# A gated cross-attention and mixture-of-experts block on one core: expert weights split during attention through DRAM, expert outputs scattered to their tokens

## The chip, the cores and the metric

The kernel runs on one core of a Trainium2 chip. The core has a matrix engine (PE; its weight loads are shown apart as PEld), a vector engine (DVE), an activation engine (ACT), GpSimd (POOL) and a sync engine (SP). SP, ACT and POOL issue DMAs; the DMAs of all three run on the same 16 DMA engines. The metric is the device time of one execution in microseconds, as the median of several runs.

## The reference

What is computed, cut to what matters:

```
x = x + tanh(g_xattn) * xattn(layernorm(x), ctx, ctx, w_q, w_k, w_v, w_o)   # x: 2048 x 256, ctx: 1601 x 256, 16 heads of 16
x = x + tanh(g_ffn)   * ffn(layernorm(x), ...)

def ffn(x):
    scores = sigmoid(x @ gate_w.T)                    # 64 experts, biased scores pick 4 of 8 groups, then 8 experts per token
    topk_w = 2.5 * chosen scores / their sum
    routed = sum over the 8 chosen experts e of topk_w * (silu(x @ Wg[e].T) * (x @ Wu[e].T)) @ Wd[e].T   # inner width 176
    shared = (silu(x @ Sg.T) * (x @ Su.T)) @ Sd.T     # inner width 352
    return routed + shared
```

## The kernel before, in words

Tokens are handled in 16 tiles of 128 (`TT`), the queries in 4 blocks of 512 (`NB`). Matrix products of the feed-forward part split each operand into a bf16 high half and a bf16 low half (the rest), so a weight of 1216 float columns (`WALL`) becomes 2432 bf16 columns (`WSPLIT`). The order of the work is written by hand, one program per engine, with semaphores between them. The stages are:

1. **Preparation** (0 to about 131 us): SP loads the inputs (lines 282 to 289), PE, ACT and DVE make keys, values and queries with POOL's help (`second_split`, `third_split`, lines 377 and 381). POOL's last operation of it is the all-reduce of line 390.
2. **Attention** (131 to 593 us): 208 steps on PE, each a score product (`scores`) and a value product (`attend`), with the exponential on ACT (line 580). From the second query block on, PE also does at fixed steps (`AT_OUT`, `AT_TURN`, `AT_ROUTE`, `AT_RANK`) the output projection, transposition, routing product and ranks of the four tiles of the block before; DVE does `residual`, `h2_parts`, `choose`, `place` and `weigh` for them. POOL splits each normalised row in two halves (`rows`, lines 398 and 400) and copies it with eight indirect DMAs (`scatter`, line 406) into `dispatch_rows`, one region per expert, one row per token and choice.
3. **Routing and the shared expert** (593 to about 733 us): the last four tiles (`LAST`), the two halves of the shared expert for all 16 tiles (`shared`, `hidden`), and the tables of tiles per expert (`TAB`). POOL loads each expert's float weights (line 416, `load_w`), lets a casting DMA make the high half (line 419, `first_part`) and subtracts for the low half (line 422, `second_part`).
4. **Experts** (about 733 to 1147 us): tiles of 128 rows, four per turn of the loops (`U`), 42 turns. PE transposes (line 947, `t1`), multiplies by gate and up (`gu`), transposes the hidden values (line 850, `t2`) and multiplies by down (`dn`). ACT does SiLU (616), evacuates (620, 626) and issues the store of the tile's result to `expert_rows` (628). DVE evacuates and splits (1392, 1272, 1398, 1400). SP loads the tiles' rows (`load`, line 310) and zeroes the row tiles behind the last row of each expert (`pad`, line 303), the first two groups of four ahead of the first load, the rest inside the loop. Addresses come from tables in SBUF by register loads (`registers`, line 272). POOL goes on splitting weights, with eight slots in `KT`.
5. **The end** (1147 to 1320 us): for each token tile, POOL gathers the eight result rows of each token with eight indirect DMAs (line 494), DVE multiplies each by its weight and adds it (line 1427), and SP stores the result (335).

Of the kernel before, what the change touches and what calls it, by code (L numbers as in the profile page):

```python
# [5 lines left out]
def flamingo_gated_block(  # L6
# [56 lines left out]
    dispatch = nc.dram_tensor("dispatch_rows", (E * REGION + P, 2 * D), bf16).ap()  # L63
# [3 lines left out]
    expert_out = nc.dram_tensor("expert_rows", (U * STEPS_MAX * P, D), f32).ap()  # L67

    ctx = ExitStack()
    with ctx:  # L70
# [9 lines left out]
        VA = sb("VA", [P, KC * NH * 32], f32)  # L80
        PR = sb("PR", [P, 3 * 4 * QB], f32)
        ACC = sb("ACC", [P, TT, D], f32)
        SCR = sb("SCR", [P, 3584], f32)
# [11 lines left out]
        zrow = sb("zrow", [P, 2 * D], bf16)  # L95
# [3 lines left out]
        turn = sb("turn", [P, 1 + NSLOT], f32)  # L99
# [15 lines left out]
        G8 = sb("G8", [P, E], f32)  # L115
# [11 lines left out]
        WK = sb("WK", [P, TT, K8], f32)  # L127
# [14 lines left out]
        VAv = VA[:, :].rearrange("p (c h d) -> p c h d", c=KC, h=NH)  # L142
# [9 lines left out]
        def h2T_cols(i):  # L152
# [20 lines left out]
        CHOSEN = NM[:, 0:TT // 2, :].rearrange("p t (u k) -> p (t u) k", k=K8)  # L173
        IDX2 = NM[:, TT // 2:TT, :].bitcast(u32).rearrange("p t (u k) -> p (t u) k", k=K8)
# [8 lines left out]
        XR = [SCR[:, 1536 + D * j:1536 + D * (j + 1)].bitcast(bf16) for j in range(4)]  # L183
        TABF = SCR[0:1, 0:5 * NTAB]
        CTB = EX[0:E, :].bitcast(bf16)
        DELTA = POS[:, :]
        A8 = SCR[:, 2560:3072]
        PX = SCR[:, 3072:3584]


# [7 lines left out]
        STG = [KT[:, (NSLOT + j) * WSPLIT:(NSLOT + j + 1) * WSPLIT].bitcast(f32) for j in range(2)] \  # L198
            + [VA[:, 4224 + WALL * j:4224 + WALL * (j + 1)] for j in range(2)]

        SW = [PR[:, (WSPLIT // 2) * s:(WSPLIT // 2) * (s + 1)].bitcast(bf16) for s in range(2)]

        RING = QT[:, 0:2 * 2 * K8 * D].bitcast(f32).rearrange("p (k n) -> p k n", k=2 * K8)

        XG = [VA[:, D * j:D * (j + 1)].bitcast(bf16) for j in range(2)] \
# [1271 lines left out]
```

## Time and profile before

| | us |
|---|---|
| median of 3 runs | 1318.55 (1313.54 to 1325.85) |
| the profiled execution, its own time | 1321.42 |
| its span in the profile | 1319.8 |
| PE busy | 1007.8 (76% of the span) |
| DVE busy | 819.7 (62%) |
| ACT busy | 710.2 (54%) |
| POOL busy | 555.7 (42%) |
| mean granted clock of PE | 0.889 |

The span runs from the first to the last instruction. The busy shares are means over stages with different limits, so the stages have to be read one by one; a row of a stage gives each engine's busy time, the granted clock of PE as a share of full speed, and the share of time in which the DMA engines were busy.

### The profile page before, as it was taken

To read this page: it belongs to the slowest core of one execution; us is meant where nothing else is said; L and a number is where in the kernel's file an instruction comes from. 1 tells how busy PE (TensorE), PEld (TensorE's weight loads), DVE (VectorE), ACT (ScalarE), POOL (GpSimd) and SP (SyncE) were. 2 spreads that over 40 slices of the span, in tenths; PEclk is the share of its full clock that TensorE was granted. 3 is DMA by queue.
4 is the path that set the end of the run, shared out by engine and by line. 5 is a ranking of instruction groups with operands and counts; after the bars stand their busy time and mean duration, and the time that the engine had idled before them with its cause. 6 is when DMAs were issued, how large, how long until landed. Compare 5 with 4: busy or idle time off the path is not lost.

```text
span 1319.8 us, 25928 instructions
## 1 busy us (share of the span) xinstructions
PE 1007.8 (76%) x7287; PEld 517.5 (39%) x7288; DVE 819.7 (62%) x2330; ACT 710.2 (54%) x1125; POOL 555.7 (42%) x601
## 2 busy tenths in 40 slices
PE   5785999999999999995567788897899999700000
PEld 2464111223232222324345566675677777500000
DVE  3887031378768776885898545564566666755575
ACT  3454899888988888880222344453455555400000
POOL 2033000013313431336575165366666256177776
PEclk8978899999999999997788899997999999955555
DMA  4070000001101110115543599899999789344443
GB/s 156 1 259 2 1 1 1 1 21 45 44 21 37 54 39 21 45 50 164 135 123 110 151 286 290 259 277 263 250 278 262 200 234 252 94 114 114 116 113 110
DMA packets 103266, 164.78 MB, mean 125 GB/s; under 512 B 13344, under 2 KB 77600, under 8 KB 103072
## 3 DMA queue, kind: packets, MB, share of 16 engines
q0 software_dynamic: 31296, 95.22, 27.1%
q1 hardware_dynamic: 47712, 46.71, 11.2%
q10 hardware_dynamic: 24192, 22.03, 4.8%
q8 instruction: 34, 0.56, 0.2%
q14 instruction: 32, 0.26, 0.1%
HBM read 85.56 MB, written 57.80 MB: 109 GB/s over the span
## 4 chain that ended last, share of the span: by engine, by line
PE 55%; DVE 13%; issue 9%; DMA 9%; POOL 6%; ACT 4%; SPq 3%; POOLq 0%; ACTq 0%; DVEq 0%
PE SP L657 25%; PE PVB L657 14%; PE M L657 9%; POOL QT L494 4%; DMA QT<-expert_rows,NM 4%; ACT PR L580 3%; PE PVB L850 2%; PE SP L947 2%; POOL KT L422 2%; DMA VA<-dispatch_rows 2%; PE SP L719 1%; DVE ACC L1427 1%; SPq L272 1%; DMA dispatch_rows<-zrow 1%; DMA KT<-KT 1%
## 5 line engine op out<-in xcount | busy, mean ns | idle before, releaser
L580 ACT ACTIVATE PR<-SP 128x1024 f32<-128x1024 f32 (+1 forms) x416 | 405.8, 1021 | 65.5 <-PE SP L657 60.1
L657 PE MATMUL SP<-QT,KT 98*128 98x512 bf16 (+1 forms) x832 | 240.5, 388 | 11.4 <-issue 8.1
L657 PE MATMUL PVB<-PR,VA 128*32 128x512 f32 (+1 forms) x1664 | 222.7, 607 | 0.1
L406 POOL DMA_INDIRECT dispatch_rows<-SCR,IDX x128 | 126.7, 990 | 223.7 <-DVE IDX L1224 189.2
L657 PE MATMUL SP<-KT,VA 128*128 x1026 | 187.4, 320 | 11.1 <-POOL KT L422 9.9
L494 POOL DMA_INDIRECT QT<-expert_rows,NM x128 | 126.0, 984 | 67.4 <-issue 31.1
L1272 DVE TENSOR_TENSOR SP<-VA,SP 128x176 f32<-128x176 f32 x202 | 69.7, 345 | 133.3 <-ACT VA L616 115.6
L657 PEld LDWEIGHTS SP<-QT,KT 98*128 98x128 bf16 (+1 forms) x832 | 52.9, 100 | 253.8 <-ACT PR L580 230.6
L616 ACT ACTIVATE VA<-SP 128x176 f32<-128x176 f32 x170 | 54.0, 318 | 170.9 <-PE SP L657 170.3
L657 PE MATMUL M<-KT,VA 88*128 x1008 | 144.5, 278 | 0.0
L657 PEld LDWEIGHTS SP<-KT,VA 128*128 128x128 bf16 x1026 | 96.8, 99 | 49.8 <-issue 14.2
L620 ACT ACTIVATE VA<-PVB 88x512 bf16<-88x512 bf16 x169 | 100.2, 593 | 18.8 <-PE PVB L850 16.5
L1427 DVE SCALAR_TENSOR_TENSOR ACC<-QT,WK,ACC 128x256 f32<-128x256 f32 x128 | 62.2, 486 | 61.5 <-DMA QT<-expert_rows,NM 56.7
L657 PEld LDWEIGHTS M<-KT,VA 88*128 88x128 bf16 x1008 | 89.6, 99 | 16.2
L850 PE MATMUL PVB<-identb,VA 128*88 128x128 bf16 x804 | 79.3, 227 | 21.3 <-issue 21.2
L1392 DVE COPY VA<-SP 128x512 bf16<-128x512 bf16 x171 | 71.8, 420 | 36.4 <-PE SP L947 30.6
L422 POOL TENSOR_TENSOR KT<-KT 128x1216 bf16<-128x1216 f32 x32 | 79.7, 2491 | 21.9 <-DMA KT<-KT 21.5
L422 POOL TENSOR_TENSOR KT<-VA,KT 128x1216 bf16<-128x1216 f32 x32 | 79.8, 2494 | 20.6 <-DMA KT<-VA 20.1
L850 PEld LDWEIGHTS PVB<-identb,VA 128*88 128x88 bf16 x804 | 68.5, 125 | 49.0 <-issue 34.7
L1150 DVE COPY SCR<-PVB 128x512 f32<-128x512 f32 x16 | 11.1, 692 | 107.7 <-PE PVB L657 107.4
L398 POOL TENSOR_SCALAR SCR<-SCR 128x256 bf16<-128x256 f32 x12 | 10.6, 879 | 148.9 <-DVE SCR L1167 148.7
L657 PEld LDWEIGHTS PVB<-PR,VA 128*32 128x32 f32 (+1 forms) x1664 | 32.8, 108 | 89.3 <-issue 87.0
(251 smaller groups left out, 1407.5 us busy)
## 6 DMA issues: line engine op xcount, KB each, us to landing
KT<-in_w POOLq DMA_DIRECT2D x34, 608.0 KB, 6.3
VA<-in_w POOLq DMA_DIRECT2D x32, 608.0 KB, 6.5
expert_rows<-VA ACTq DMA_DIRECT2D x126, 128.0 KB, 5.2
VA<-dispatch_rows SPq DMA_DIRECT2D x86, 128.0 KB, 5.0
PR<-dispatch_rows SPq DMA_DIRECT2D x86, 128.0 KB, 5.4
KT<-VA POOLq DMA_DIRECT2D x32, 304.0 KB, 6.7
KT<-KT POOLq DMA_DIRECT2D x32, 304.0 KB, 7.3
dispatch_rows<-zrow SPq DMA_DIRECT2D x65, 128.0 KB, 3.7
```

What stands on the lines that cost most here:

```text
L406: eng.indirect_dma_start(out=dispatch, out_offset=bass.IndirectOffsetOnAxis(ap=IDX[:, i, k:k + 1], axis=0), in_=XR[i % 4], in_offset=None) ...
L422: eng.tensor_tensor(lo, STG[st], hi, ALU.subtract).then_inc(w_split, 1)
L494: eng.indirect_dma_start(out=RING[:, r, :], out_offset=None, in_=expert_out, in_offset=bass.IndirectOffsetOnAxis(ap=IDX2[:, i, k:k + 1], a ...
L580: eng.activation(PRv[0:r, n % 3, 2 * p:2 * p + 2, :], SP4[0:r, 1024 * p:1024 * p + 1024].rearrange("p (h q) -> p h q", h=2), ACT.Exp).then ...
L616: eng.activation(SIL[j], GUP[j][:, 0:IW], ACT.Silu).then_inc(e_sil, 1)
L620: eng.activation(HT[j][0:I2, :], HTP[j][0:I2, :], ACT.Copy).then_inc(e_te, 1)
L657: return eng.matmul(o, l, r, start=start, stop=stop, **kw)
L850: x = eng.transpose(HTP[j][0:I2, P * q:P * (q + 1)], HHL[j][:, q // 2, I2 * (q % 2):I2 * (q % 2 + 1)], identb[:, :])
L947: x = eng.transpose(XTP[j % 2][:, P * q:P * (q + 1)], XG[j][:, P * q:P * (q + 1)], identb[:, :])
L1272: return eng.tensor_tensor(up, SIL[j], up, ALU.mult)
L1392: eng.tensor_copy(XT[j], XTP[j]).then_inc(e_xt, 1)
L1427: eng.scalar_tensor_tensor(out=ACC[:, i, :], in0=RING[:, r, :], scalar=WK[:, i, k:k + 1], in1=ACC[:, i, :], op0=ALU.mult, op1=ALU.add).the ...
```

## The change

**Weights.** POOL issues six casting DMAs early in the preparation, which write the high half of all 66 weight sets (64 experts, 2 halves of the shared one) from `in_w` in DRAM to `weight_parts` in DRAM. SP then brings 264 parts (a quarter of a set: 304 float columns and the 304 bf16 columns of the high half) into four buffers, POOL subtracts (`low_half`), and SP stores the low half to `weight_parts`. `PARTS_BEFORE` says how many parts stand ahead of each token tile's scatter in POOL's program. In the expert stage SP loads whole split weights (608 KB) into the eight slots; POOL's loads, casts and subtractions there are gone.

**Rows.** A dispatched row is 284 floats wide (before 256 floats' worth): the two halves, eight weights, eight choice numbers, eight expert numbers, and the number of the token's result row. DVE makes the two halves (`row_parts`), which POOL did, and `weigh` runs for the last four tiles in the routing stage, where it ran in the end stage.

**Results.** DVE picks a tile's weight and destination by comparing expert numbers (`match`, one set of four small operations per turn), ACT applies the weight on evacuation and copies the picked values (`current`), POOL makes the destinations (`dest`) and scatters the result rows (`store`) so that a token's eight rows are contiguous. The end loads 16 slabs of 1 MB and sums eight rows each. ACT loads the tiles' rows, SP the weights. All 64 zero tiles are written ahead of the first row load, from `pad_rows` in DRAM. The zeroing of `expert_rows` is gone.

**Attention.** The value operand interleaves ones with the values of two heads (smaller `VA`); its products have the same shapes.

The core of the diff, first the constants and tensors:

```
-    NSTG = 4
-    NSLOT = 8
+    LEAD = 6
+    DW = D + 28
+    NPART = 4
+    PART = WALL // NPART
+    NSET = 4
...
+    slabs = nc.dram_tensor("expert_rows", ((S + P) * K8, D), f32).ap()
+    w_parts = nc.dram_tensor("weight_parts", (E + 2, P, WSPLIT), bf16).ap()
+    CASTS = [(E, E + 2)] + [(e, min(e + 13, E)) for e in range(0, E, 13)]
...
+        PARTS_BEFORE = (120, 134, 148, 162, 198, 212, 226, 240, 264, 264, 264, 264)
```

SP's program:

```
-            eng.dma_start(expert_out[T_MIN * P:, :].rearrange("(t p) n -> p t n", p=P),
...
+            def part_in(n):
+                (e, q), s = PARTS[n], n % NSET
+                if n >= NSET:
+                    eng.wait_ge(lo_stored[s], 16 * (n // NSET))
...
+                eng.dma_start(PF[s], w_in[e, :, PART * q:PART * (q + 1)]).then_inc(p_loaded[s], 16)
+                eng.dma_start(PH[s], w_parts[e, :, PART * q:PART * (q + 1)]).then_inc(p_loaded[s], 16)
+            def part_out(n):
+                (e, q), s = PARTS[n], n % NSET
+                eng.wait_ge(pool_lo, n + 1)
+                eng.dma_start(w_parts[e, :, WALL + PART * q:WALL + PART * (q + 1)], PH[s]).then_inc(lo_stored[s], 16)
+            for n in range(len(PARTS)):
+                if n >= NSET - 1:
+                    part_out(n - (NSET - 1))
+                part_in(n)
...
+            eng.wait_ge(pe_qk, 2 * NB * NG * KC)
+            for s in range(2):
+                eng.dma_start(SW[s], w_parts[E + s, :, :]).then_inc(sh_loaded[s], 16)
+            for e in range(NSLOT):
+                eng.dma_start(KT[:, e * WSPLIT:(e + 1) * WSPLIT], w_parts[e, :, :]).then_inc(w_loaded[e], 16)
+            eng.wait_ge(dve_pad, 1)
+            for e4 in range(E // U):
+                first = registers(eng, TAB[0:1, PADR.start + e4 * U:PADR.start + (e4 + 1) * U], E * REGION - P)
                 for j in range(U):
+                    eng.dma_start(dispatch[ds(first[j], P), :], pad_rows[(e4 * U + j) % 8, :, :]).then_inc(padded[e4 * U // 8], 16)
...
+            for i in range(TT):
+                eng.dma_start(SLAB[i], slabs[P * K8 * i:P * K8 * (i + 1), :].rearrange("(p k) n -> p (k n)", k=K8))\
+                   .then_inc(slab_loaded[i], 16)
```

POOL's program:

```
+            eng.wait_ge(x_loaded, 16)
+            for g, (a, b) in enumerate(CASTS):
+                eng.dma_start(w_parts[a:b, :, 0:WALL], w_in[a:b, :, :]).then_inc(hi_cast[g], 16)
...
+            def low_half(n):
+                s = n % NSET
+                eng.wait_ge(p_loaded[s], 32 * (n // NSET + 1))
+                eng.tensor_tensor(PH[s], PF[s], PH[s], ALU.subtract).then_inc(pool_lo, 1)
...
+            def store(evacuated, j):
...
+                eng.indirect_dma_start(out=slabs, out_offset=bass.IndirectOffsetOnAxis(ap=DEST[j], axis=0),
+                                       in_=YB[j], in_offset=None).then_inc(y_stored[j], 16)
```

ACT's program:

```
-                eng.dma_start(expert_out[ds(t * P, P), :], YB[j]).then_inc(y_stored[j], 16)
+                eng.activation(YB[j], YP[j % 2], ACT.Copy, scale=CUR[:, j, 0:1]).then_inc(e_ye, 1)
...
+            for g in range(E // 8):
+                eng.wait_ge(padded[g], 16 * 8)
+            first = registers(eng, TAB[0:1, RT.start:RT.start + U], E * REGION + (SPARES - 1) * P)
...
+                first = registers(eng, TAB[0:1, ds(i * U + (RT.start + 2 * U), U)], E * REGION + (SPARES - 1) * P)
...
+                    load_next(i, j, first[j])
+                current(i + 1, i * U + U)
```

DVE's program:

```
+            def row_parts(i, h2):
+                if i >= 4:
+                    eng.wait_ge(scattered[i % 4], 16 * K8 * (i // 4))
+                xr = XRB[i % 4]
+                link(eng.tensor_copy(xr[:, 0:D], h2))
+                link(eng.tensor_tensor(xr[:, D:2 * D], h2, xr[:, 0:D], ALU.subtract))
...
+                weigh(i, SCOL[j])
...
+            def match(t, loaded, before, links):
+                for j in range(U):
+                    eng.wait_ge(xg_loaded[j], loaded)
...
+                eng.tensor_reduce(SLAB_SUM[i % 2], SLAB[i].rearrange("p (k n) -> p n k", k=K8), AX.X, ALU.add).then_inc(dve_slab, 1)
+                eng.wait_ge(dve_slab, i + 1)
+                eng.tensor_tensor(ACC[:, i, :], ACC[:, i, :], SLAB_SUM[i % 2], ALU.add).then_inc(dve_out, 1)
```

Three places show how the instructions move. On POOL, around the scatter of token tile 0, before (`SCR` holds the row parts, `IDX` the row numbers):

```order
L390 ISA shmax<-shmax 128x1 [waits dve_top]
L398 ISA
L398 TENSOR_SCALAR SCR<-SCR 128x256 [waits dve_h2]
L400 TENSOR_TENSOR SCR<-SCR 128x256 [waits pool_xr]
L406 DMA dispatch_rows<-SCR,IDX 139392x512 [waits dve_idx,pool_xr]
L406 DMA dispatch_rows<-SCR,IDX 139392x512 x7
```

And the same place of the change (`WST` holds the part buffers), after 119 more subtractions:

```order
L491 TENSOR_TENSOR WST<-WST 128x304 [waits p_loaded3]
L479 IOTA SCR 128x8
L480 IOTA SCR 128x1
L485 DMA dispatch_rows<-SCR,IDX 140800x284 [waits dve_meta,pool_token]
L485 DMA dispatch_rows<-SCR,IDX 140800x284 x7
L491 TENSOR_TENSOR WST<-WST 128x304 [waits p_loaded0]
```

The scatter now stands behind 120 subtractions, and the splitting of rows is gone from POOL. On SP, from the last part to the first group of zero tiles of the change (before, only lines 303 and 272 stood here, for two groups, and the loads of line 310 came next):

```order
L350 DMA weight_parts<-WST 128x304 [waits pool_lo] x3
L363 DMA KT<-weight_parts 128x2432 [waits lo_stored3,lo_stored2,pe_qk,lo_stored1,lo_stored0]
L363 DMA KT<-weight_parts 128x2432
L365 DMA KT<-weight_parts 128x2432 x8
L297 TENSOR_LOAD WST [waits dve_pad]
L297 ISA x8
L372 ISA
L372 DMA dispatch_rows<-pad_rows 16x2272
```

The last two rows come four times in a group, and there are 16 such groups, one behind the other. On ACT, the start of a turn of the expert loop, before:

```order
L642 ISA
L615 REGISTER_ALU [waits e_h]
L616 ACTIVATE VA<-SP 128x176 [waits e_gu]
L619 REGISTER_ALU [waits tiles_done]
L620 ACTIVATE VA<-PVB 88x512 [waits e_t2]
```

And of the change:

```order
L718 ISA
L297 TENSOR_LOAD WST
L297 ISA x8
L721 REGISTER_ALU
L655 REGISTER_ALU [waits e_h]
L656 ACTIVATE VA<-SP 128x176 [waits e_gu]
L659 REGISTER_ALU [waits tiles_done]
L660 ACTIVATE VA<-PVB 88x512 [waits e_t2]
```

A register load of four addresses now stands ahead of the turn's first SiLU.

## Rows read from the trace of the kernel before

**Rows 1.** Busy time by stage: us, busy (instructions) per engine, PE clock, DMA share, GB/s

```profile
131.00:593.00 462.00, 457.15 (x2688) 114.42 (x2688) 276.07 (x856) 407.11 (x429) 106.36 (x115) 0.99 0.08 26
264.00:594.00 330.00, 326.84 (x1960) 88.05 (x1952) 250.06 (x814) 288.87 (x308) 105.72 (x114) 1.00 0.11 38
593.00:733.00 140.00, 88.33 (x589) 61.24 (x589) 107.32 (x325) 29.48 (x70) 83.36 (x80) 0.81 0.46 133
733.00:1151.00 418.00, 372.32 (x3398) 284.16 (x3398) 243.09 (x687) 214.49 (x508) 211.67 (x221) 0.96 0.87 242
1151.00:1320.00 169.00, 0.00 (x0) 0.00 (x0) 102.70 (x215) 0.00 (x0) 125.64 (x128) 0.50 0.40 112
```

**Rows 2.** Groups of POOL instructions: busy us, mean ns; then idle us before them

```profile
L377 POOL TENSOR_TENSOR SCR<-SCR 128x256 f32<-128x256 f32 x5 | 3.3, 666 | 12.6 <-issue 6.8 <-ACT SCR L550 5.8
L406 POOL DMA_INDIRECT dispatch_rows<-SCR,IDX x128 | 126.7, 990 | 223.7 <-DVE IDX L1224 189.2
```

**Rows 3.** DMA issues, some of one stretch: count, KB each, us to landing

```profile
dispatch_rows<-zrow SPq DMA_DIRECT2D x12, 128.0 KB, 1.7
out<-ACC SPq DMA_DIRECT2D x16, 128.0 KB, 2.5
PR<-dispatch_rows SPq DMA_DIRECT2D x32, 128.0 KB, 3.1
VA<-dispatch_rows SPq DMA_DIRECT2D x86, 128.0 KB, 5.0
expert_rows<-zrow SPq DMA_DIRECT2D x1, 8192.0 KB, 26.8
```

**Rows 4.** Timeline of SP's queue at the start: start us, duration us, instruction

```profile
1.39 0.42 SPq L283 DMA_DIRECT2D PR<-in_wkv  x1
1.86 0.42 SPq L284 DMA_DIRECT2D PR<-in_wq  x1
```

**Rows 5.** Timeline of POOL: two all-reduces of the preparation, first scatter

```profile
67.23 0.40 POOL L370 PARTITION_ALL_REDUCE knall<-kmax  x1 [59.15 <-DVE kmax L1078]
...
126.73 0.38 POOL L390 PARTITION_ALL_REDUCE shmax<-shmax  x1 [5.77 <-issue]
...
288.84 1.31 POOL L406 DMA_INDIRECT dispatch_rows<-SCR,IDX  x1 [26.79 <-DVE IDX L1224]
```

**Rows 6.** Timeline of the routing stage, POOL and DVE

```profile
617.76 0.33 DVE L1272 TENSOR_TENSOR SP<-VA,SP 128x176 f32<-128x176 f32 x1
...
626.84 2.48 POOL L422 TENSOR_TENSOR KT<-VA,KT 128x1216 bf16<-128x1216 f32 x1 [2.61 <-DMA KT<-VA]
626.86 2.75 DVE L1314 TENSOR_TENSOR QT<-QT 128x256 bf16<-128x256 f32 x1
...
634.22 0.43 DVE L1314 TENSOR_TENSOR QT<-QT 128x256 bf16<-128x256 f32 x1
```

**Rows 7.** Groups of DVE instructions in 250 to 590 us: busy us, mean ns, idle

```profile
L1214 DVE TENSOR_REDUCE MK<-SCR 128x64 bf16<-128x512 f32 x12 | 12.9, 1071 | 0.4
L1223 DVE TENSOR_REDUCE W<-SCR 128x8 f32<-128x512 f32 x12 | 8.2, 686 | 0.4
```

**Rows 8.** Timeline of the start of the expert stage

```profile
718.91 6.49 SPq L303 DMA_DIRECT2D dispatch_rows<-zrow  x8
733.24 1.93 SPq L303 DMA_DIRECT2D dispatch_rows<-zrow  x4
733.33 1.03 PE L947 MATMUL SP<-identb,VA 128*128 128x128 bf16 x8 [2.43 <-issue]
736.91 0.96 SPq L310 DMA_DIRECT2D VA<-dispatch_rows  x2
```

**Rows 9.** Timeline of a late turn of the expert loop, and of its last evacuation

```profile
1130.98 0.41 PE L850 MATMUL PVB<-identb,VA 128*88 128x128 bf16 x4 [0.21 <-issue]
1139.62 0.32 ACT L616 ACTIVATE VA<-SP 128x176 f32<-128x176 f32 x1 [0.93 <-PE SP L657]
1139.63 0.42 PE L850 MATMUL PVB<-identb,VA 128*88 128x128 bf16 x4 [0.23 <-issue]
...
1146.92 0.38 ACT L626 ACTIVATE PR<-M 128x256 f32<-128x256 f32 x1
```

More of the change, by code:

```diff
@@ L215, in flamingo_gated_block @@
+        o += 2 * IW
+        HT = [VA[:, o + 256 * j:o + 256 * (j + 1)].bitcast(bf16) for j in range(2)]
+        TAB = WST[0:1, 0:5 * NTAB].bitcast(i32)
+        PACK = WST[0:1, 5 * NTAB:6 * NTAB].bitcast(i32)
         XTP = [BANKS[j][:, 0:256].bitcast(bf16) for j in range(2)]
@@ L305, in load @@
-            def load(t4, first_time=False):
-                first = registers(eng, TAB[0:1, ds(t4 * U + RT.start, U)], E * REGION)
-                for j in range(U):
-                    if not first_time:
-                        eng.wait_ge(e_t1, t4 * U + (j + 1 - U))
-                    eng.dma_start(XG[j], dispatch[ds(first[j], P), :]).then_inc(xg_loaded[j], 16)
-            eng.wait_ge(dve_pad, 1)
-            pad(0)
-            pad(1)
-            eng.wait_ge(rest_zero, 16)
-            eng.wait_ge(dummy_zero, 16)
@@ new lines, in part_out @@
+            def part_out(n):
[6 more added lines that the diff above has]
+                part_in(n)
+            for n in range(len(PARTS) - (NSET - 1), len(PARTS)):
+                part_out(n)
+            for s in range(NSET):
+                eng.wait_ge(lo_stored[s], 16 * parts_of(s))
@@ new lines, in _ @@
+            eng.wait_ge(dve_tab, 1)
+            for j in range(NSLOT):
+                w_next(0, j, j + LEAD >= NSLOT)
+            with eng.Fori(1, E // NSLOT - 1) as i:
+                for j in range(NSLOT):
+                    w_next(i, j)
+            for j in range(NSLOT):
+                w_next(E // NSLOT - 1, j, j + LEAD < NSLOT)
+            n = eng.value_load(TAB[0:1, COUNT], min_val=T_MIN // U, max_val=STEPS_MAX)
+            for j in range(U):
+                eng.wait_ge(y_stored[j], n * 16)
@@ new lines, in _ @@
+            eng.nop().then_inc(sp_tail, 1)
+            eng.wait_ge(e_gu, n * U + 3)
+            eng.nop().then_inc(sp_tail, 1)
+            eng.wait_ge(e_cur, n + 1)
+            for i in range(TT):
+                eng.dma_start(SLAB[i], slabs[P * K8 * i:P * K8 * (i + 1), :].rearrange("(p k) n -> p (k n)", k=K8))\
+                   .then_inc(slab_loaded[i], 16)
+            for i in range(0, TT, 2):
+                eng.wait_ge(dve_out, i + 2)
+                eng.dma_start(out[P * i:P * (i + 2), :].rearrange("(t p) n -> p t n", p=P), ACC[:, i:i + 2, :]).then_inc(out_done, 16)
@@ L481, in _ @@
[L481 to L495 removed]
+                                           in_=xr, in_offset=None).then_inc(scattered[i % 4], 16)
@@ new lines, in _ @@
+            eng.wait_ge(dve_rows, 1)
+            n = eng.value_load(TAB[0:1, COUNT], min_val=T_MIN // U, max_val=STEPS_MAX)
+            for j in range(U):
+                dest(0, j, first_time=True)
+                eng.wait_ge(e_dest, j + 1)
+                if j >= 1:
+                    store(j, j - 1)
+            with eng.Fori(1, n) as i:
+                for j in range(U):
+                    dest(i, j)
+                    eng.wait_ge(e_dest, i * U + (j + 1))
+                    store(i * U + j, (j - 1) % U)
@@ L634, in _ @@
             ht_evac(0, 0)
+            for j in range(2, U):
+                eng.wait_ge(e_t1, j + 1)
+                load(first[j], j)
             n = eng.value_load(TAB[0:1, COUNT], min_val=T_MIN // U, max_val=STEPS_MAX)
+            first = registers(eng, TAB[0:1, RT.start + 2 * U:RT.start + 3 * U], E * REGION + (SPARES - 1) * P)
             for t in range(U):
```

402 lines of the change are left out of this document (202 added, 200 removed).

## The prediction

> **What bounds the kernel now.** I read the busy time by stage first, then the chain of waits stage by stage, then timelines where a wait ends last. Attention is PE's: 457 us busy of 462 at full clock [rows 1]. In the routing stage DVE is busiest, and from 617.76 us on, where it first takes up the shared expert's hidden values, it has little idle time [rows 1, 6]. In the expert stage the DMA engines are busy 0.87 of the time with PE at 372 of 418 us: weights, casts and rows together hold it in the first half, PE in the second, where a turn of four tiles takes 1139.63 - 1130.98 = 8.65 us [rows 1, 9]. The 42 turns took 1147.3 (last evacuation's end) - 733.3 (first transposition) = 414 us, a mean of 9.86. The end is 172.5 us of the span (1319.8 - 1147.3) in which PE stands still and POOL issues 128 gathers [rows 1, 9].
>
> All sums are made against the span of the profiled execution, 1319.8 us; that execution took 1321.4, the median is 1318.55, so a span S stands for a median of about S - 1.2.
>
> **The end: -87.** Removed: the 172.5 us. Put in: the last tile's scatter (about 0.3 wait + 0.99 issue [rows 2] + 2.4 to 2.8 landing, taken as 2.4 near the 2.5 of an HBM store [rows 3]) 3.7; SP's wake 0.5; a first slab of 1 MB, at 8.4 MB in 26.8 us = 313 GB/s [rows 3] 3.4 + 2 fixed = 5.4; then 16 slabs, at the slower of transfer and DVE. Transfer is 16.8 MB / 313 GB/s = 54 us, 3.35 a slab. DVE's sum of 2048 inputs is not in the trace. Its bounds are two reductions of 512 inputs: contiguous 0.686 us, strided 1.071 us [rows 7]. Less 0.06 fixed, times four, that is 2.6 or 4.1 us. The slab's view is strided, so I take 4.1, plus 0.35 for the addition and 0.1 for links: 16 x 4.55 = 73. Last store 0.35 + 2.5. Sum 85.4. At the other bound the transfer decides, 54 to 57, 17 less.
>
> **Start of the expert stage: +60.** Before, two groups of zero tiles go ahead of the first row load. Now SP issues all 16 groups first and ACT waits for all. A group is a register load of four (736.91 - 733.24 - 1.93 = 1.74) and four DMAs (1.93) [rows 8]: 16 x 3.67 = 58.7. Bounds: 4 x 0.12 an issue if the merged 16-row form is cheap, 35; the x8 row with its register load, (6.49 + 1.8) x 8 = 66. I take the row nearest, 58.7. Then the last lands (1.7 [rows 3]), ACT's register load 1.8, one issue 0.4 and a landing of 2.1. Before, 717.1 (end of the table SP waits for; 718.91 less 1.8) to 733.3 was 16.2. Now 1.8 is within the first group: 58.7 + 1.7 + 1.8 + 0.4 + 2.1 = 64.7, so +48.5. On top, the routing stage's DVE work: `weigh` for four tiles, each 2 x 0.69 for its 512-wide operations and 7 links and five short ones, 2.7, so 10.8; `row_parts` for four, 0.3 + 0.43 + links, 3.3; less two POOL collisions that vanish, 2.75 and another of about the same (a DVE subtraction that takes 0.43 alone took 2.75 beside POOL's 2.48 [rows 6]), 5. Net +9. POOL's scatters there are hidden by the zero tiles. With 3 for small stalls in attention, the first transposition moves from 733.3 to about 794.
>
> **The expert loop: -16.** Gone are the casts (66 x 304 KB through the DMA engines) and POOL's 2.5 us subtractions. What is left per tile is rows in, rows out and 236 KB of weights, so PE should set the pace: 42 x 8.65 = 363. What the loop gains in work: ACT issues a row load in place of a store (same size), `current` 0.2, and the register load of 1.74 ahead of the turn's first SiLU. That SiLU starts 0.93 us after ACT's last work [rows 9], and behind it come DVE's three splits, then PE's `t2`. So I take 0.5 of the 1.9 as exposed. DVE's `match` (four operations of 0.16 to 0.2, 0.8) waits for the fourth row tile of the next turn, issued about 3.3 us before DVE comes there; such a load lands in 3.1 us late in the loop (the x32 row) and in 5.0 over the whole of it [rows 3], 3.1 being the case once the casts are gone; 0.2 exposed. 42 x 0.7 = 29, start 5: 398 against 414. Bounds 363 and, at the old mean 9.86 + 0.5, 435.
>
> **Attention: +3.** PE's own work is unchanged. The question is whether the 264 low halves are ready. POOL begins them after the all-reduce at 126.73 + 0.4 [rows 5]. SP pays three issues a part, 0.42 + 0.05 each [rows 4], 1.4; and a buffer waits for its store, where two parts take the store's landing L + 1.0 (two load issues): L is 1.7 (SBUF to DRAM, 128 KB) to 2.5 [rows 3], so T = 1.4 to 1.75 us a part. I take 1.5. POOL's subtraction of 304 columns is near the 256-wide 0.666 [rows 2], 0.76, and not the limit. A scatter holds POOL for 8 x 1.28 = 10.2 (0.99 and about 0.3 between two; 128 of the like fill the end's 169 us [rows 1, 2]); in it four buffers fill, which POOL clears at 0.9 each. So the last part is ready at 127 + 264 T + 8 (13.8 - 4 T) = 237 + 232 T: 585 for 1.5. Two round trips (15) later the shared weights are in, 600; they are needed about 4 us before 617.76 [rows 6]. Scatter 0, idle for its indices until 288.84 before [rows 5], now starts at 127 + 120 T = 307, but DVE needs it only four tiles later. So the work is covered up to T = 1.6; each 0.1 above costs 23 us of PE's time.
>
> The Trainium skill ("SBUF — State Buffer", The DMA setup-cost knee) gives every DMA about 2 us plus bytes at 436 GB/s. For 78 KB that is 2.2, so T = 1.6 as an estimate from that page, the very edge. By it the sum would be 10 us higher. Rows 3's 1.7 is below that page's fixed cost, and the trace decides for the shorter.
>
> **Sum.** 1319.8 + 3 + 9 + 48.5 - 16 - 87 = 1277 of span, 1276 as a median.
>
> **Rivals.** (a) *Low halves late*: T = 1.75 gives 643, weights at 658 against 613: +45, 1321; T = 1.9 gives 678, +80, 1356, slower than before. It decides from T = 1.8 on. For it: L of 2.5 in rows 3, casts that share the DMA engines until about 147 us (41 MB at 313 GB/s from 16 us), waits I did not count. Against: the 1.7. 20%. (b) *DVE and POOL collide in attention.* POOL's subtraction would run half the time (0.76 of 1.5), and DVE has some 276 operations with two SBUF inputs for twelve tiles. A mean wait of 0.5 x 0.38 = 0.19 is 52 us on DVE, which is busy 250 of 330 there [rows 1]. It fits in the sum but not at each place where PE waits for DVE; half exposed is +25, 1301. 8%. The collision of rows 6 is this mechanism. The Trainium skill ("SBUF — State Buffer", SBUF: two separate sides) has it as a port pair shared by the two, locked for a whole instruction; by that rule, the trace agrees, 2.75 against 0.43. (c) *The casts hold POOL in the preparation*: no issue of 1664 rows is in the trace. If POOL writes 128 rows in at most the 0.99 of an indirect DMA [rows 2], 8448 take up to 65 us. They begin when x has landed, some 16 us in, and the all-reduce is due at 67.23 [rows 5]: up to +14, or with a wait for room in the queue +45, 1291 to 1321. 8%. (d) *The loop waits for rows*: if the row tiles land in 5 us as in the crowded first half, `match` holds DVE 1.7 us a turn, 42 x 1.0 more: 1319. 7%. (e) The forecast, 57%, with its own range 1235 to 1303 (reduction -17, zero tiles -24, loop from -35 to +20).
>
> **Chances.** This kernel can be told from no change at about 1%. Faster by over 1% (below 1305): nearly all of (e), 0.56; of (a) 0.03, (b) 0.05, (c) 0.04, (d) 0.02: 0.70. Within 1%: (a) 0.08, (b) 0.02, (c) 0.03, (d) 0.03, 0.16. Slower: 0.14, nearly all (a). For eight in ten, 1230 to 1335.
>
> **What would show it.** The last `low_half` of POOL ends near 585 and PE runs without gaps to 593; beyond 610, rival (a). PE's routing products in attention waiting for DVE: (b). POOL's first all-reduce later than 67: (c). SP's zero-tile groups last near 59 us, first row transposition near 794. Turns of 9.3 us, with the gap at the turn's start; gaps at DVE's `match`: (d). Slab sums of 4.1 us each, 73 us in all. I am wrong most if the part rate is above 1.6 us, or if the turns do not come near PE's pace.

## The result, and the profile after

The changed kernel takes 1399.3 us (median of 4 runs, 1392.0 to 1404.3) against 1319.9 of the kernel before on the same chip: a ratio of 1.060, 95% interval 1.053 to 1.067. It is slower by 6%, and outside the predicted range (1230 to 1335). The profiled execution took 1398.7 us with a span of 1396.5.

The changed kernel by stages, to be read against [rows 1] (start:end, length, busy time of PE, PEld, DVE, ACT, POOL with the number of instructions, granted clock, DMA share, GB/s):

```profile
137.00:627.00 490.00, 466.48 (x2688) 115.61 (x2688) 312.64 (x879) 408.37 (x429) 266.35 (x334) 0.97 0.67 183
627.00:762.00 135.00, 79.26 (x515) 54.46 (x516) 96.33 (x323) 25.62 (x63) 68.66 (x78) 0.80 0.35 129
762.00:836.00 74.00, 9.84 (x84) 6.92 (x81) 10.11 (x39) 3.97 (x9) 0.00 (x0) 0.58 0.47 134
836.00:1323.00 487.00, 406.40 (x3390) 285.67 (x3390) 271.07 (x853) 220.20 (x550) 211.45 (x336) 0.97 0.54 168
1323.00:1397.00 74.00, 0.00 (x0) 0.00 (x0) 62.91 (x32) 0.00 (x0) 0.57 (x1) 0.53 0.64 258
```

PE has 24 us of gaps in attention, where it had 5; it stands still from 774 to 834 us; and in the expert stage it is busy 406 of 487 us. Only the end went as it was meant to. Set beside the forecast:

| stretch of the span | before | forecast | after | miss |
|---|---|---|---|---|
| start to SP's register read for the zero tiles | 717.1 | 729.1 | 760.5 | +31 |
| from there to the first row transposition | 16.2 | 64.7 | 73.4 | +9 |
| first transposition to the last evacuation | 414 | 398 | 487.9 | +90 |
| last evacuation to the end | 172.5 | 85.4 | 74.7 | -11 |
| span | 1319.8 | 1277 | 1396.5 | +119 |

**The first 762 us.** GpSimd's low halves, and what PE waited for (us in total, times, longest) from 480 to 620:

```profile
L491 POOL TENSOR_TENSOR WST<-WST x264: 747/763/1305, 139.7 to 634.2; 128x304 bf16<-128x304 f32 x132
...
  DMA WST<-weight_parts: 204.5, 230
```
```profile
PE M L738 <- DVE SCR L1261: 17.4, 4, 11.5
```

One subtraction takes 0.76 us as forecast, but 230 of the 264 wait for their part. The last one starts at 634.2; 585 was forecast. The scatters stand among the parts and slide with them, DVE's `row_parts` waits for a scatter of four tiles back, and PE's router products wait for DVE:

```profile
538.25 0.71 DVE L1254 CAST SCR<-SCR 128x256 bf16<-128x256 f32 x1 [11.82 <-DMA dispatch_rows<-SCR,IDX]
```
```profile
DVE SCR L1254 <- DMA dispatch_rows<-SCR,IDX: 35.5, 5, 11.8
```

Attention begins 5.5 us late (first score product 137.57, before 132.03) and takes 29 us longer: its last value product ends at 627.0, before at 592.6. PE's waits for DVE are two thirds of that; for the rest its own products take longer, 466 us busy against 457, at a granted clock of 0.97 against 0.99 [rows 1]. The routing stage, from there to SP's register read, takes 133.5 us instead of 124.6. Together that is the 43 us by which the table's first line grew (12 forecast). In the routing stage, too, it is the late scatters: one of DVE's five waits for them, 9.7 us, falls there. PE waits for the shared weights only once, 1.35 us:

```profile
644.44 1.07 PE L738 MATMUL SP<-KT,QT 128*128 128x352 bf16 x6 [1.35 <-DMA KT<-weight_parts]
```

**Zero tiles.** SP's timeline, behind the last low half, and PE's first transpositions:

```profile
632.60 2.76 SPq L350 DMA_DIRECT2D weight_parts<-WST  x3
636.77 0.84 SPq L363 DMA_DIRECT2D KT<-weight_parts  x2
637.65 5.06 SPq L365 DMA_DIRECT2D KT<-weight_parts  x8
762.39 65.40 SPq L372 DMA_DIRECT2D dispatch_rows<-pad_rows  x64
```
```profile
833.93 1.18 PE L1027 MATMUL SP<-identb,VA 128*128 128x128 bf16 x8 [59.57 <-DMA VA<-dispatch_rows]
```

The row of 65.40 us leaves out the register read ahead of its first DMA, which begins at 760.5. From group to group it is 4.1 us (3.67 forecast): the four DMAs take 2.6 where the forecast had 1.93, the read 1.5 where it had 1.74. With a slower first group, the 16 take 67.3 us (58.7 forecast). The tail from the last issue to the transposition is 6.1 (6.0 forecast).

**The expert loop.** `match` starts once a turn. Its register operation shows the pitch: (1314.8 - 846.5) / 41 = 11.42 us. Before, 414 us made 9.86 for each of the 42 turns, and the forecast was 9.35:

```profile
L1488 DVE TENSOR_TENSOR QT<-VA,QT x43: 191/192/194, 835.9 to 1314.9; 128x32 f32<-128x32 f32 x43
L1488 DVEq FUSED_REGOPS  x42: 46/46/46, 846.5 to 1314.8; - x42
```

Who waited, in all (us in total, times, longest):

```profile
DVE QT L1488 <- DMA VA<-dispatch_rows: 81.3, 15, 62.0
ACT VA L656 <- DVE QT L1498: 93.1, 39, 4.6
ACT VA L656 <- issue: 59.5, 38, 1.9
```

The 62.0 is the one wait ahead of the loop, so DVE waits for rows only 14 times in 42 turns, 19.3 us together. The large sum is ACT's: its SiLU (line 656) waits for the end of `match` (line 1498) 93.1 us.

One turn on ACT's timeline, and `match` of the same turn on DVE's:

```profile
1151.40 0.34 ACTq L669 DMA_DIRECT2D VA<-dispatch_rows  x1
1151.87 0.21 ACT L682 ACTIVATE QT<-QT 128x8 f32<-128x8 f32 x1 [0.34 <-ACT QT L666]
1154.01 0.32 ACT L656 ACTIVATE VA<-SP 128x176 f32<-128x176 f32 x1 [1.93 <-issue]
1154.22 0.58 ACT L660 ACTIVATE VA<-PVB 88x512 bf16<-88x512 bf16 x1
1154.69 0.47 ACT L666 ACTIVATE QT<-M,QT 128x256 f32<-128x256 f32 x1
1157.19 0.34 ACTq L669 DMA_DIRECT2D VA<-dispatch_rows  x1
1157.65 0.32 ACT L656 ACTIVATE VA<-SP 128x176 f32<-128x176 f32 x1 [2.49 <-DVE QT L1498]
```
```profile
1156.04 0.19 DVE L1488 TENSOR_TENSOR QT<-VA,QT 128x32 f32<-128x32 f32 x1 [0.58 <-DMA VA<-dispatch_rows]
```

The fourth row load is issued at 1151.40 and `match` can start at 1156.04, 4.6 us later. ACT may not issue the first load of the next turn before `match` is done, because `match` reads the buffer which that load overwrites. So ACT stands still for 2.49 us in mid-turn, and the SiLU that is next in its program stands behind the load. The 1.93 us ahead of the turn's first SiLU is the register read. In the 28 turns in which DVE does not wait for rows, `match` comes late all the same. The read delays the SiLU, the SiLU DVE's three splits, and `match` stands behind them:

```profile
1313.31 0.32 ACT L656 ACTIVATE VA<-SP 128x176 f32<-128x176 f32 x1 [1.53 <-issue]
...
1316.00 0.34 ACTq L669 DMA_DIRECT2D VA<-dispatch_rows  x1
1316.47 0.32 ACT L656 ACTIVATE VA<-SP 128x176 f32<-128x176 f32 x1 [2.00 <-DVE QT L1498]
```

**The end.** DVE's first slab; 16 of them at a pitch of 3.96 us. The slabs arrive faster than that: from 1330 to 1365 the DMA engines move 423 GB/s, where the forecast had 313:

```profile
1330.49 3.59 DVE L1521 TENSOR_REDUCE SCR<-QT 128x256 f32<-128x2048 f32 x1 [8.46 <-DMA QT<-expert_rows]
1334.12 0.43 DVE L1523 TENSOR_TENSOR ACC<-ACC,SCR 128x256 f32<-128x256 f32 x1
```

### The profile page after: what moved, and what is told of

Read it like the earlier page. It is cut to its first block, busy times and chain, and to the rows that moved or that the text cites. A ratio compares the mean times of both kernels' runs of the same rounds, so it can differ in the third digit from the quotient of the medians.

```text
span 1396.5 us, 27689 instructions
## 1 busy us (share of the span) xinstructions
PE 1048.0 (75%) x7285; PEld 518.8 (37%) x7286; DVE 842.8 (60%) x2374; ACT 718.0 (51%) x1181; POOL 579.6 (42%) x813
## 4 chain that ended last, share of the span: by engine, by line
DMA 24%; DVE 19%; PE 17%; SPq 12%; issue 11%; POOL 9%; ACTq 5%; ACT 2%; DVEq 0%; POOLq 0%
DMA weight_parts<-WST 15%; POOL dispatch_rows L485 7%; PE SP L738 5%; PE M L738 5%; DMA VA<-dispatch_rows 4%; DVE SCR L1521 4%; SPq L345 3%; SPq L344 3%; DMA WST<-weight_parts 3%; SPq L372 3%; POOL WST L491 3%; ACTq L297 2%; PE PVB L931 2%; ACTq L669 2%; DVE SP L1363 2%
## 5 line engine op out<-in xcount | busy, mean ns | idle before, releaser
L491 POOL TENSOR_TENSOR WST<-WST 128x304 bf16<-128x304 f32 x264 | 206.6, 786 | 211.6 <-DMA WST<-weight_parts 204.5
L517 POOL DMA_INDIRECT expert_rows<-QT x168 | 172.3, 1025 | 219.9 <-ACT QT L666 157.7
L738 PE MATMUL SP<-KT,VA 128*128 (+1 forms) x1218 | 212.4, 314 | 48.9 <-DVE VA L1472 19.9
L656 ACT ACTIVATE VA<-SP 128x176 f32<-128x176 f32 x170 | 53.9, 317 | 218.5 <-DVE QT L1498 93.1
L738 PEld LDWEIGHTS SP<-KT,VA 128*128 128x128 bf16 (+1 forms) x1218 | 116.0, 99 | 96.7 <-issue 59.7
L738 PE MATMUL M<-KT,VA 88*128 x1008 | 149.9, 283 | 0.0
L1027 PE MATMUL SP<-identb,VA 128*128 128x128 bf16 x688 | 69.2, 224 | 59.6 <-DMA VA<-dispatch_rows 59.6
L931 PEld LDWEIGHTS PVB<-identb,VA 128*88 128x88 bf16 x804 | 62.5, 125 | 88.1 <-DVE VA L1480 78.4
L512 POOL TENSOR_SCALAR QT<-QT 128x1 uint32<-128x1 f32 x168 | 39.7, 237 | 131.6 <-ACT QT L682 126.9
L666 ACT ACTIVATE QT<-M,QT 128x256 f32<-128x256 f32 x168 | 79.0, 470 | 13.4 <-PE M L738 13.2
L1027 PEld LDWEIGHTS SP<-identb,VA 128*128 128x128 bf16 x688 | 55.0, 100 | 64.9 <-DMA VA<-dispatch_rows 60.0
```

Of the source, the lines that this page charges most:

```text
L491: eng.tensor_tensor(PH[s], PF[s], PH[s], ALU.subtract).then_inc(pool_lo, 1)
L517: eng.indirect_dma_start(out=slabs, out_offset=bass.IndirectOffsetOnAxis(ap=DEST[j], axis=0), in_=YB[j], in_offset=None).then_inc(y_stored ...
L666: eng.activation(YB[j], YP[j % 2], ACT.Copy, scale=CUR[:, j, 0:1]).then_inc(e_ye, 1)
L738: return eng.matmul(o, l, r, start=start, stop=stop, **kw)
L931: x = eng.transpose(HTP[j][0:I2, P * q:P * (q + 1)], HHL[j][:, q // 2, I2 * (q % 2):I2 * (q % 2 + 1)], identb[:, :])
L1027: x = eng.transpose(XTP[j % 2][:, P * q:P * (q + 1)], XGB[j][:, P * q:P * (q + 1)], identb[:, :])
```

## The experiments

Each is the changed kernel with one edit, unless it says more; differences are between medians, against 1399.3. The kernel before had medians of 1318 to 1322 beside them.

### The expert loop

**The register read later.** In ACT's loop the `registers` line moves:

```
             with eng.Fori(1, n) as i:
-                first = registers(...)
...
                     y_out(i * U + j, j, i * 16)
+                    if j == 0:
+                        first = registers(...)
                     load_next(i, j, first[j])
```

> In the expert loop ScalarE reads its four registers behind the first y evacuation of a turn instead of ahead of the first SiLU; nothing else is changed. Theory M (a ring sets the turn: the fourth row load of a turn is issued, lands 4.6 us later, VectorE's match takes 0.95 us, then ScalarE issues the first row load, and three tiles later the fourth one, 5.7 us): the read then lies under ScalarE's wait for match, the ring is not shortened, turns stay at 11.4 us and the time at 1399, within 10 us. Theory R (the register read of 1.9 us delays the SiLU and through it TensorE, every turn): turns fall by 1 to 1.9 us, the time by 40 to 80 us.

Measured: 1360.9 us, 38 less; ratio to before 1.031 (1.028 to 1.034). The pitch is (1277.3 - 842.0) / 41 = 10.62 us:

```profile
L1489 DVEq FUSED_REGOPS  x42: 46/46/46, 842.0 to 1277.3; - x42
```

Theory M in its pure form falls, since it gave the read no price. Theory R's 1 to 1.9 us is not quite reached either. The read had a price of 0.8 us in a turn. That it had it by pushing SiLU, splits and `match` back in the turns in which rows were there in time is how I read the timelines; no run separates these turns from the others.

**Row attributes copied.** DVE copies each row's 28 attribute columns, and `match` moves from the turn's first step to its third:

```
+            def attrs(j, loaded):
+                eng.wait_ge(xg_loaded[j], loaded)
+                eng.tensor_copy(ATT[:, j, :], XG[j][:, D:DW]).then_inc(e_att, 1)
...
                 eng.wait_ge(e_t1, i * U + (j + 5))
-                eng.wait_ge(e_match, i + 2)
+                eng.wait_ge(e_att, i * U + (j + 5))
```

> VectorE copies the 28 attribute columns of each row tile to a tile of their own as soon as it is loaded, and makes match from that tile in the third step of a turn; a row load waits for the copy of its own buffer, no longer for match. Theory M: the ring is cut. The turn falls from 11.4 us to 9.3 to 9.7 (8.65 of TensorE's pace and 0.5 to 1 of the register read), 42 turns give 70 to 90 us back: about 1320. Theory R: the register read stays where it is, so the turn stays above 10.5 and the time above 1360. Theory P (rows land late because the DMA engines are full, whatever waits for them): the first transposition of a tile would then wait for its rows, and the gain is below 30 us.

Measured: 1329.1 us, 70 less; ratio to before 1.0075 (1.0045 to 1.0104). Pitch (1245.8 - 846.1) / 41 = 9.75 us, at the upper edge of theory M's 9.3 to 9.7, and the gain is the lower end of its 70 to 90; R's turn above 10.5 falls:

```profile
L1492 DVEq FUSED_REGOPS  x42: 46/46/46, 846.1 to 1245.8; - x42
```

Inside the loop DVE no longer waits ahead of `match`, nor ACT for it. That row loads had to wait for `match` is what the loop lost most by, and full DMA engines (P) are not, since the same rows now arrive in time. The edit cuts the ring through the next rows' landing and takes `match` out of the way of the turn's SiLUs, both at once; how the 70 us divide between the two is not shown.

**Both.**

> The copied row attributes and the late register read together, on the expert loop alone. The attributes alone gave 9.75 us a turn, the late read alone 10.62, from 11.42. If the two costs add (theory A), the turn is near 8.95 and the time near 1295; if the late read only gained by shortening the same ring (theory M), it gives nothing more here, the turn stays at 9.7 and the time at 1329.

Measured: 1340.7 us, ratio to before 1.016 (1.009 to 1.023), 12 more than with the copied attributes alone; pitch (1261.0 - 852.2) / 41 = 9.97. Both theories missed: the late read costs here. PE's waits from 850 to 1245, first with the attributes alone, then with both:

```profile
PE PVB L933 <- issue: 24.4, 39, 0.9
PE PVB L933 <- DVE VA L1482: 2.1, 6, 0.5
```
```profile
PE PVB L934 <- DVE VA L1483: 21.7, 34, 0.8
PE PVB L934 <- issue: 13.6, 37, 0.7
```

At the turn's start the read delays a SiLU that PE hardly waits for; behind the first evacuation it delays the second SiLU, and PE then waits for the splits as well.

### The zero tiles

**On three queues.** SP issues groups 0 to 6, ACT 7 to 11 behind its last shared evacuation, POOL 12 to 15 behind its last scatter.

```
+        def pads(eng, groups):
+            eng.wait_ge(dve_pad, 1)
+            for e4 in groups:
+                first = registers(eng, ...)
+                for j in range(U):
+                    eng.dma_start(dispatch[ds(first[j], P), :], pad_rows[(e4 * U + j) % 8, :, :])...
```

> The 16 groups of four zero tiles are issued by SyncE (7), ScalarE (5, behind its last shared evacuation) and GpSimd (4, behind its last scatter) instead of all by SyncE. Theory I (the issue sets the 65.4 us: 4.09 us a group, register read and four DMAs): SyncE's 7 groups take 29 us, ScalarE's five begin near 771 and end near 792, so the row loads start near 795 instead of 831: -33 to -38 us, about 1363. Theory T (the transfers set it, 64 x 142 KB read and written): the last tile lands as late as before, within 8 us, and the time stays within 1%. A part of I that could fail: GpSimd's DMA issue of 128 rows may cost more than SyncE's; at 2 us a DMA its four groups take 40 us and the gain is 25.

Measured: 1354.8 us, 45 less; ratio to before 1.027 (1.023 to 1.030). The rows are of SP, ACT and POOL:

```profile
761.23 28.66 SPq L315 DMA_DIRECT2D dispatch_rows<-pad_rows  x28
```
```profile
770.63 19.18 ACTq L315 DMA_DIRECT2D dispatch_rows<-pad_rows  x20
```
```profile
761.68 2.18 POOL L315 DMA_DIRECT2D dispatch_rows<-pad_rows  x4 [2.76 <-issue]
...
772.69 2.17 POOL L315 DMA_DIRECT2D dispatch_rows<-pad_rows  x4 [1.39 <-issue]
```

ACT's first row load stands at 796.73 instead of 831.66: 35 us, as theory I said. The issue was the price and not the transfer, though with three issuers the tiles land later, SP's in 5.4 us (median) instead of 2.6. POOL is the quickest issuer here: its fourth group starts 11.0 us after its first, 3.7 a group, so the doubt about it falls. SP's and ACT's groups are 4.1 us apart; their rows leave out the first read, so dividing them by the groups gives too little. The other 10 us are not accounted for (the span of the profiled run is 44.6 below; the loop's pitch is 11.20 us instead of 11.42, which makes 9 of them, for no reason that was tested).

### Low halves, scatters, shared weights

**Scatters earlier.** `PARTS_BEFORE` alone:

```
-        PARTS_BEFORE = (120, 134, 148, 162, 198, 212, 226, 240, 264, 264, 264, 264)
+        PARTS_BEFORE = (99, 106, 116, 123, 147, 155, 166, 173, 195, 203, 212, 219)
```

> Only the numbers are changed that say after how many low halves each scatter comes: 99, 106, 116, 123, 147, 155, 166, 173, 195, 203, 212, 219 instead of 120 ... 264, so that every scatter stands near the time at which its indices are ready; 45 parts are left behind the twelfth. Theory L (what costs the 39 us between the start of attention and the table of the zero tiles is that the last low half ends at 635, and the shared weights are loaded behind it): attention ends near 598 instead of 627, but the last low half near 645 to 680, and the shared expert waits for its weights: the time stays within 1.5% of the changed kernel, or gets worse. Theory S (the scatters come late, VectorE's row parts wait for them and TensorE's router products for VectorE, and that is the loss): -28 us, about 1371.

Measured: 1426.8 us, 28 more. SP's load of the shared weights, and two stretches:

```profile
688.43 0.81 SPq L363 DMA_DIRECT2D KT<-weight_parts  x2
```
```profile
600.00:640.00 40.00, 20.14 (x98) 9.90 (x96) 25.68 (x55) 9.85 (x10) 25.13 (x31) 0.77 0.62 179
640.00:690.00 50.00, 0.00 (x0) 0.00 (x0) 0.00 (x0) 0.00 (x0) 24.28 (x33) 0.50 0.72 198
```

Attention ends at 610 instead of 627 (theory L had 598), and from 640 PE, DVE and ACT stand still for 50 us until the shared weights come, behind a last low half at 686. Theory L holds: without late scatters, the end of the low halves sets the stage, because SP loads the shared weights behind it.

**Shared weights first.** The same, and SP loads the shared weights behind part 226:

```
                 part_in(n)
+                if n == 226:
+                    eng.wait_ge(pe_qk, 2 * NB * NG * KC)
+                    for s in range(2):
+                        eng.dma_start(SW[s], w_parts[E + s, :, :]).then_inc(sh_loaded[s], 16)
```

> The scatters stand as in the run with earlier scatters, and SyncE loads the shared expert's weights behind the load of part 226 (a wait for attention's last score product stands ahead of them), not behind the last low half; the other 37 parts follow while the shared expert runs. Theory L (the shared expert's late weights are what the earlier scatters turned the loss into): TensorE stands still for some 5 us at 609 instead of 50 (640 to 690), the table of the zero tiles comes near 735 instead of 793, and the time near 1370, 28 below the changed kernel and 56 below the run with earlier scatters. Theory C (the routing stage is as long because the rest of the low halves and casts crowd it): the table stays above 755 and the gain is below 10 us.

Measured: 1377.8 us, 49 below the run before and 21.5 below the changed kernel; ratio to before 1.044 (1.036 to 1.052). Theory L holds. The zero tiles start at 740.15 though the eight expert weights are loaded only from 697 on, behind the last low half. So 22 of the 43 us by which the first stretch had grown were an order in POOL's and SP's programs, not work: 16 in attention and 6 in the routing stage.

**Three sets, and no reload.** Two kernels ask what sets a part's pitch, 1.63 us between 144 and 334 (117 parts). The first has three buffers; the second leaves out the load of the high half, so that all low halves are zero:

```
-    NSET = 4
+    NSET = 3
```
```
-                eng.dma_start(PH[s], w_parts[e, :, PART * q:PART * (q + 1)]).then_inc(p_loaded[s], 16)
```

> Three buffer sets for the low halves instead of four; nothing else is changed. Theory Q (SyncE's three issues a part, 0.43 + 0.05 us each, set the pitch: 1.44 of the 1.62 us): the pitch stays near 1.62 and the last low half near 635. Theory W (the way of a part through its buffer, load 2.3, subtraction 0.8, store 2.3, waits between, some 6.4 us, divided by the sets, sets it): the pitch goes to 6.4 / 3 = 2.1 us and the last low half ends near 750.

> The bf16 high half of a part is no longer loaded back; GpSimd subtracts the part from itself, so that the low halves are zero, a change of what is computed. SyncE then issues two DMAs a part. Theory Q: the pitch falls to 1.0 to 1.1 us, the last low half ends near 480 to 510, attention ends near 599, the table of the zero tiles comes near 725 and the time near 1360. Theory W: a part's way through its buffer stays near 6 us, the pitch near 1.5 us, the last low half above 600 and the time above 1385.

Measured: 1492.1 us (one run) with three sets, last low half at 737; 1366.4 us (one run) without the reload, last low half at 590.

```profile
L491 POOL TENSOR_TENSOR WST<-WST x264: 748/762/1305, 139.9 to 737.4; 128x304 bf16<-128x304 f32 x132
...
  DMA WST<-weight_parts: 308.3, 243
```
```profile
L490 POOL TENSOR_TENSOR WST<-WST x264: 683/694/1204, 145.0 to 590.0; 128x304 bf16<-128x304 f32 x132
```

Three sets: theory W (77 parts between 144 and 298 us, a pitch of 2.03; 2.1 and a last low half near 750 expected). No reload: 111 parts between 145 and 300, a pitch of 1.41, near W's 1.5 and not the 1.0 to 1.1 of Q, although SP then issues 0.96 us a part. A part's way through its buffer (load, subtraction, store, and the waits between) is 4 x 1.63 = 6.5 us, with three sets 3 x 2.03 = 6.1, with one load fewer 4 x 1.41 = 5.6, and the number of buffers divides it. W's two other figures for the last run missed, though: the last low half came at 590 and not above 600, and the time is near Q's 1360.

**Casts after the preparation.**

```
-            for g, (a, b) in enumerate(CASTS):
+            for g, (a, b) in enumerate(CASTS[0:2]):
...
             eng.partition_all_reduce(shmax[:, 1:2], ...)
+            for g, (a, b) in enumerate(CASTS): ...
```

> GpSimd issues the casts of the shared experts and the first 13 experts as before, and the other four groups only behind its second all-reduce, so that the DMA engines are free from about 35 to 133 us. Theory D (the stretch of 5.5 us by which attention starts later, at 137.6 instead of 132.0, is instructions that are fetched slowly while 41 MB of casts fill the DMA engines): the second all-reduce is back near 127 and attention starts near 132; the late casts then share the DMA engines with the low halves, whose pitch rises above 1.62 us up to about 250, so that the last low half ends at 635 or later and the whole stays within 1% of 1399. Theory N (the preparation is longer for its new work, such as the split halves of wo or V's copies): attention still starts at 137.

Measured: 1453.3 us, 54 more. POOL's second all-reduce and its low halves:

```profile
127.67 0.38 POOL L471 PARTITION_ALL_REDUCE shmax<-shmax  x1 [5.85 <-issue]
...
160.39 0.76 POOL L494 TENSOR_TENSOR WST<-WST 128x304 bf16<-128x304 f32 x1 [5.79 <-DMA WST<-weight_parts]
166.41 0.76 POOL L494 TENSOR_TENSOR WST<-WST 128x304 bf16<-128x304 f32 x1 [5.26 <-DMA WST<-weight_parts]
```

Theory D holds for half of its first half: with the engines free the all-reduce is back from 132.53 to 127.67, so the early casts had cost it 5 us. But attention starts at 135.07, only 2.5 us earlier than in the changed kernel and not at 132, and what about the casts slows the preparation (D names the fetching of instructions) is not shown. Its second half was far too mild. Beside the casts a part takes 6 us instead of 1.6, because each of its transfers lands late, and the last low half starts at 693 instead of 634. Landing times from 140 to 200:

```profile
q0 software_dynamic: 4422, 10.64, 91.3%
...
WST<-in_w SPq DMA_DIRECT2D x10, 152.0 KB, 8.2
weight_parts<-WST SPq DMA_DIRECT2D x11, 76.0 KB, 11.2
```

In the changed kernel the first of these rows reads 2.3. The Trainium skill ("DMA: Bandwidth & Descriptors", Queues, rings and completion order) says that a DMA engine serves its queues in turn, a whole packet from each. By that rule a small transfer beside a large one waits at every turn. The trace agrees in direction, 8.2 against 2.3 us.

### Versions that beat both kernels

> The copied attributes, the late register read, the zero tiles on three queues (SyncE 6 groups, ScalarE 4, GpSimd 6) and the shared weights behind part 226 with the earlier scatters, in one kernel. If the gains add (70 + 44 + 28 and 0 to 34 for the read): 1399 less 142 to 176 = 1223 to 1257, faster than the kernel before by 5 to 7%. Against it: with the zero tiles earlier, the expert weights (8 slots) must have landed by then; and GpSimd's chain of an index conversion and a scatter, about 2.1 us a tile, 8.5 us a turn, may set the turn once the rest is gone, at 9 us or more.

Measured: 1288.3 us, ratio to before 0.976 (0.968 to 0.984), 31 above the upper end of what adding the gains gave. Of these, 6.5 are the shared weights' gain, 21.5 us when measured alone and 28 in the sum. The pitch is (1209.6 - 797.2) / 41 = 10.06 us, near that of both loop edits together (9.97); against the 9.75 of the attributes alone that costs 13 of them.

> As the kernel with all four edits, but with ScalarE's register read where it was, at the turn's start, since with the copied attributes the late read made the turn longer (10.05 us against 9.75). Expected: 42 x 0.3 = 13 us below that kernel's 1288, near 1275, 3.4% faster than the kernel before.

Measured: 1277.2 us, ratio to before 0.968 (0.964 to 0.972). It is as expected. The gains of the three edits as measured alone, 70, 45 and 21.5, would give 1263. The turns account for the gap of 14: at (1198.0 - 792.6) / 41 = 9.89 us it is 0.14 longer than with the attributes alone, 6 us in all, and the 9 us that the pitch had gained with the zero tiles on three queues do not show up on top of it. Why they don't is not shown.

**Sums on two engines**, on top of the three edits:

```
+            for i in range(1, TT, 2):
+                eng.wait_ge(slab_loaded[i], 16)
...
+                for k in range(K8):
+                    x = mm(BANKS[i // 2 % 2][:, 0:D], identf[:, :], sl[:, k, :], k == 0, k == K8 - 1)
+                x.then_inc(pe_slab, 1)
```

> As the kernel with three edits; in the end TensorE sums every second slab by eight products of the identity with the slab's 256-column pieces into one PSUM bank, and VectorE adds that bank to the result. VectorE then has 8 slab sums of 3.96 us and 8 additions near 0.45, 35 us in all, instead of 16 x 3.96 = 63. Theory V (VectorE's sums set the end: its slabs have landed by then, 16.8 MB at 423 GB/s are 40 us): the end shrinks from 74 to 50 to 55 us, the time to about 1255. Theory B (the transfers set it): no change.

Measured: 1263.4 us, ratio to before 0.957 (0.953 to 0.961), 14 us below the kernel with three edits (about 22 expected). PE's timeline, one slab in 16 records, two for each product:

```profile
1240.49 3.72 PE L746 MATMUL SP<-KT,identf 128*128 128x256 f32 x16 [1.20 <-DMA KT<-expert_rows]
```

From SP's first slab load to the end it is 50.9 us (1206.95 to 1257.8), before the edit 70.9 (1203.84 to 1274.7): the end shrank as theory V said, and the other 3 us of the profiled run (1274.7 - 1257.8 = 16.9) were lost ahead of it. PE now waits for slabs at most of its sums, so the transfers set most of what is left, 351 GB/s from 1230 on; why not the 423 of the changed kernel is open.

## Why the prediction was wrong

- **The expert loop, -16: wrong by 90 us, three quarters of the miss.** The step that failed is the price of `match`, 0.2 us exposed a turn, and of the register read, 0.5. Cutting `match` out of the loads' way gave 11.42 - 9.75 = 1.67 us a turn, moving the read 0.8 (in this program, and the two don't add). I priced each as a delay of the engine that waits. I had written that the fourth row tile is issued 3.3 us before DVE comes for it and lands in 3.1 to 5.0, and rival (d) allowed 1.0 us more a turn for that. (My 3.1 was the quicker of two rows of that stretch; the other row tiles landed in 3.9.) I did not follow the wait onward: ACT's next load waits for `match`, and SiLUs stand behind that load. Taking that wait away gave 70 us. The remaining 0.4 us a turn (9.75 against 9.35) is not explained.
- **Rival (d)** named the right place, but not what costs: DVE's own waits for rows are 19.3 us in all, below the 42 that it gave. Its sum was off as well, since 1.7 us a turn less the 0.2 of the forecast is 1.5, or 63 us.
- **Attention, +3: wrong.** Covered up to T = 1.6, I wrote, and took 1.5; by my own formula the edge is 1.56 (237 + 232 T + 15 = 614). It is 1.63, and parts start 13 us later than counted. I divided the store's landing plus one microsecond by two. The runs show that the whole way through the buffer counts, 6.1 to 6.5 us, divided by the sets. The low halves of rival (a) came late, but its path was not the one that cost: PE waited 1.35 us for the shared weights. What I had as harmless, that DVE needs a scatter only four tiles later, was the path: DVE waited 35.5 us for scatters, and behind it PE.
- **The landing time** in that sum was the store's, 1.7 us by [rows 3]. The store of a part lands in 1.7 us with three sets and in 2.2 without the reload, the loads in 2.3 to 2.4. The Trainium skill ("SBUF — State Buffer", The DMA setup-cost knee) gives 2.2 us for 76 KB, as an estimate from its fixed cost and rate. The traces agree for all but the stores of the run with three sets. The landing time was thus not the fault; the loads, the subtraction and the waits, which the sum left out, were.
- **Routing stage, +9: right by luck.** It grew by 9, but DVE waits in it 9.7 us for a late scatter, which the forecast did not have. In the run with the shared weights first, where that wait is gone, the stage takes 127.3 us against 124.6, so the new work of DVE costs about 3, where I had summed 9.
- **Zero tiles, 64.7 us: right in mechanism, 9 short.** The term that was mis-sized is the group, 4.1 us instead of 3.67, and in it the four DMAs, 2.6 instead of 1.93.
- **The end, -87: right, 11 us too cautious.** The slab sum is 3.58 us with its addition partly overlapped, 3.96 together, where I took 4.1 and 0.45. DVE bounds it, as said.
- **Rival (b), DVE and POOL colliding:** in the changed kernel, PE's waits for DVE in attention are mainly those behind late scatters. Where the scatters are early (shared weights first), PE waits 7.9 us for DVE in attention, and that bounds what a collision can have cost there; the rival had 25. **Rival (c), casts holding POOL:** the six issues take 5.4 us in all, and the first all-reduce is at 66.50 (before 67.23). But the early casts do lengthen the preparation, by 5 us up to the second all-reduce, a way I had not named.
- **The range** ended at 1335 because each bound was taken on its own; the loop's upper bound, 435, was the old mean pitch plus 0.5, and nothing in that sum could show that loads would wait for `match`.

## What to carry to other kernels

When a change puts a wait between two loads of the same buffer, follow the ring all the way round: what the wait releases, what is queued behind it on the in-order engine, and when the ring comes back. Reading a buffer's small part into a place of its own cuts such a ring for 0.2 us an operation. A staging pipeline's pitch is the whole way of a piece through its buffer divided by the number of buffers; check it first against the issues, and put what others wait for ahead of what nobody waits for in the same queue.

## What the runs showed that was not expected

- Small transfers beside casting DMAs land in 8 to 11 us instead of 2.3, and a pipeline of four buffers slows from 1.6 to 6 us a piece. In the preparation the same casts delayed the second all-reduce by only 5 us.
- POOL issues four DMAs of 128 rows with register addresses in 2.2 us, and a group with its register read takes it 3.7. SP takes 2.6 and 4.1.
- Moving a register read of 1.9 us gains 38 us in one program and loses 12 in another that differs in where `match` stands: by PE's waits, its price is that of the SiLU behind it, not its own length.
